# Gated cross-attention and a two-expert feed-forward on one Trainium2 core: the score stack in two row halves, copied by pairs of samples

**Profiler page.** The page is one execution under the profiler, slowest core; times in us unless marked ns, Lnnn a source line. Parts: engine busy times, 40 slices in busy tenths (PEclk is TensorE's granted clock), DMA queues, the critical chain, the costliest instruction groups (busy, mean ns, idle before and its releaser), DMA issues.

```text
span 361.2 us, 7960 instructions
## 1 busy us (share of the span) xinstructions
PE 281.3 (78%) x2934; PEld 208.4 (58%) x2934; DVE 245.5 (68%) x812; ACT 182.0 (50%) x341; POOL 119.4 (33%) x222
## 2 busy tenths in 40 slices
PE   0310737597795995965959998879999999999994
PEld 0100415365563663633637665558888988888774
DVE  6830845589395793872867886868888889768432
ACT  5476024376483772753845768835444453343230
POOL 3950322356153372531320223113151350530320
PEclk9999999899698796996987999969999999999999
DMA  6537461733717427636153000000101010010000
GB/s 173 130 93 150 109 138 29 153 87 87 143 24 135 104 55 158 132 67 141 25 131 81 6 5 5 2 0 2 31 0 31 1 31 29 0 31 31 2 29 29
DMA packets 35824, 23.54 MB, mean 65 GB/s; under 512 B 6786, under 2 KB 33610, under 8 KB 35786
## 3 DMA queue, kind: packets, MB, share of 16 engines
q1 hardware_dynamic: 35306, 23.03, 28.5%
q10 hardware_dynamic: 480, 0.02, 0.1%
HBM read 7.25 MB, written 2.10 MB: 26 GB/s over the span
## 4 chain that ended last, share of the span: by engine, by line
PE 34%; issue 17%; DMA 15%; DVE 12%; SPq 12%; POOL 7%; ACT 2%; DVEq 0%; POOLq 0%; ACTq 0%
DMA stack<-max_rows 13%; PE bank L863 7%; PE bank L809 6%; PE bank L774 6%; PE bank L796 6%; PE bank_max L894 4%; DVE negmax L1049 4%; SPq L329 4%; SPq L331 3%; SPq L326 3%; POOL rstd L490 2%; DMA X<-in_x_dram 2%; POOL x_part L494 2%; POOL base L506 1%; PE bank_max L783 1%
## 5 line engine op out<-in xcount | busy, mean ns | idle before, releaser
L1049 DVE TENSOR_REDUCE negmax<-bank 128x4 f32<-128x512 f32 x128 | 87.1, 684 | 66.6 <-PE bank L774 65.7
L597 ACT ACTIVATE probs<-bank 128x512 f32<-128x512 f32 x128 | 75.7, 595 | 76.6 <-PE bank L796 75.4
L796 PE MATMUL bank<-stack 128*128 128x128 bf16 x512 | 54.9, 235 | 28.5 <-DMA stack<-max_rows 27.9
L774 PE MATMUL bank<-stack 125*128 125x128 bf16 x512 | 57.5, 244 | 23.3 <-DMA stack<-part 21.6
L774 PEld LDWEIGHTS bank<-stack 125*128 125x128 bf16 x512 | 35.4, 107 | 44.4 <-DMA stack<-part 22.5
L809 PE MATMUL bank<-probs,vpad 128*32 128x128 f32 x1024 | 57.6, 300 | 1.4 <-issue 0.7
L796 PEld LDWEIGHTS bank<-stack 128*128 128x128 bf16 x512 | 35.8, 105 | 38.4 <-DMA stack<-max_rows 29.2
L863 PE MATMUL bank<-u_part,b_part 128*128 128x512 f32 x192 | 52.6, 402 | 0.1
L649 ACT ACTIVATE h<-bank,bi_col 128x512 f32<-128x512 f32 x32 | 22.0, 688 | 46.0 <-PE bank L863 46.0
L863 PEld LDWEIGHTS bank<-u_part,b_part 128*128 128x128 f32 x192 | 35.8, 190 | 8.7 <-ACT h L649 0.5
L894 PE MATMUL bank_max<-woT,hsum 128*128 128x128 f32 x256 | 30.7, 278 | 1.9 <-DVE hsum L1200 1.7
(11 more groups left out here) (117 smaller groups left out, 426.2 us busy)
## 6 DMA issues: line engine op xcount, KB each, us to landing
stack<-part SPq DMA_DIRECT2D x64, 128.0 KB
stack<-part SPq DMA_DIRECT2D x16, 256.0 KB
X<-in_x_dram SPq DMA_DIRECT2D x8, 256.0 KB, 5.3
kin<-in_ctx_dram SPq DMA_DIRECT2D x8, 256.0 KB, 6.8
V<-in_ctx_dram SPq DMA_DIRECT2D x8, 256.0 KB, 7.0
out_dram<-res SPq DMA_DIRECT2D x8, 256.0 KB, 2.3
stack<-bias_line SPq DMA_DIRECT2D x8, 48.0 KB
stack<-max_rows SPq DMA_DIRECT2D x16, 24.0 KB
```

The source lines that it names most:

```text
L597: act.activation(probs[:, i % 4, :], sc2[i % 2][:, :], ACT.Exp).then_inc(s_exp, 1)
L774: mm = pe.matmul(sc1[i % 2][:, j * 128:(j + 1) * 128], stack[0:MAX_ROW, s, h, q0:q0 + 128], stack[0:MAX_ROW, s, h, 512 + q0:640 + q0], sta ...
L796: mm = pe.matmul(sc2[i % 2][:, j * 128:(j + 1) * 128], stack[:, s, h, 512 + q0:640 + q0], stack[:, s, h, q0:q0 + 128], start=True, stop=True)
L1049: dve.tensor_reduce(negmax[:, p % 2, n % 2, c * G:(c + 1) * G], bank_cols(sc1[i % 2]), AX.X, ALU.max, negate=True).then_inc(s_max, 1)
```

**Timings so far.**

| what | value |
|---|---|
| runs of the kernel (3) | 361.8, 362.15, 365.38 us; median 362.15 |
| the profiled execution: from its first to its last instruction | 361.2 us |
| PE, DVE, ACT, POOL busy in it | 281.3, 245.5, 182.0, 119.4 us |
| chain that ended last: issue, transfers of the maxima | 17%, 13% of the span |
| moved by DMA | 23.54 MB in 35824 packets |

**Reference program.**

```python
x = x + tanh(g_xattn) * attention(ctx, layernorm(x), b, seq_len)
x = x + tanh(g_ffn) * ffn(layernorm(x), ...)

def attention(memory, query, b, seq_len):          # B=32, S=128, 16 heads, dh=8
    k_mem, v_mem = split(memory, 2, axis=2)
    logits = einsum('bhqd,bhkd->bhqk', Q * dh ** -0.5, Kh) + b
    logits = logits + MASK_VALUE * (1 - valid)      # keys from seq_len on are masked
    return einsum('bhqk,bhkd->bhqd', softmax(logits), Vh)

def ffn(h, ...):                                    # 8 experts, top 2, shared wi and wo, LoRA of rank 16
    top_v, top_i = top_k(softmax(h @ gate_w.T + gate_b), 2)
    out = sum over experts e of gate[e] * (relu(h @ wi.T + bi + lora_e(h)) @ wo.T + bo)
```

**Patch.** The stack has two row halves now. A half is 64 rows and holds 8 heads: row `64*a + 8*d + r`, with r = 0 to 5 the six products, r = 6 bias and mask, r = 7 the maximum (their three parts lie in the rows of d = 0 to 2, the rows of the other d hold zeros). Every row is written by some transfer; ahead of them only slot 0 is filled with ones (DVE and POOL, 2048 words a partition each), and the maximum's rows of each slot are cleared by a transfer. A score matmul contracts 64 rows; unit order `UNITS1` for pass 1 and `UNITS2` for pass 2 puts them on opposite halves at each step, and the new `scores` issues their matmuls alternately. Slots: 4. One transfer copies a product of a pair, queries and keys together, from 128 partitions to 16 rows of 8 heads (128 KB in runs of 256 columns), six a pair; bias, ones and cleared max rows are 128 KB a quad each, the maxima of a pair 64 KB. `max_to_stack` is issued by ACT. Pass 2 runs `LAG` = 5 samples behind pass 1 (4 before), so that it starts a pair at i = 1. `split_max` moves from DVE to POOL, at the head of POOL's step q, and `transpose_max` one unit later on PE. The prelude prepares 3 pairs from batches of 2 samples, with K and V loaded apart; K of these pairs is permuted by ACT, x normalised by DVE, the bias is made on POOL and placed by matmuls (`place_bias`, `copy_line`), two of the six products are issued by ACT; pass 1 waits for its pair, not for its quad. The weights have tiles of their own.

```diff
-TERM_STEP = 15
-BIAS_ROW = 120
-MAX_ROW = 125
+STEP = 8
+BIAS_ROW = 6
+MAX_ROW = 7
...
-    SLOTS = 3
+    SLOTS = 4
+    HP = H // 2
+    ROWS = 2 * DH
...
-        LEAD = 4
-        WEIGHTS_AT = PAIRS - LEAD + 1
-        BATCHES = [(0, 4), (4, 8), (8, 16), (16, 24), (24, B)]
+        LEAD = 3
+        LAG = 5
+        WEIGHTS_AT = PAIRS - LEAD
+        BATCHES = [(0, 2), (2, 4), (4, 8), (8, 12)] + [(n, n + 4) for n in range(12, B, 4)]
...
+        UNITS1 = (2, 0, 3, 1)
+        UNITS2 = (0, 2, 1, 3)
+
+        def score_rows(u):
+
+            a = 64 * (u // 2)
+            return slice(a, a + 64), 4 * (u % 2)
...
+        def products(p, r):
+
+            s, t, c0 = (p // 2) % SLOTS, (p // 2) % 2, 256 * (p % 2)
+            dst = stack[r:r + STEP * (ROWS - 1) + 1:STEP, s, :, :].rearrange("p h (s c) -> p h s c", s=2)
+            first, step = QPART[r], PARTS + KPART[r] - QPART[r]
+            return dst[:, :, :, c0:c0 + 256], part[:, t, first:first + step + 1:step, c0:c0 + 256]
...
+            def pair_to_stack(p, i):
+
+                sp.wait_ge((s_t1, s_t2, s_t3)[i], p + 1)
+                for r in residues(i)[0:1 if i == 1 and p < LEAD else None]:
+                    sp.dma_start(*products(p, r)).then_inc(s_stack[p % len(s_stack)], 16)
...
             load_k(0)
             load_x(1)
             load_k(1)
-            sp.dma_start(b_rows[:, :], b.rearrange("(o k) -> o k", o=1).to_broadcast([B, S])).then_inc(s_b, 16)
-            for Q in range(2, QUADS):
-                load_x(Q)
-            sp.wait_ge(s_bias, 6)
+            sp.wait_ge(s_pool_const, ZEROS)
+            sp.wait_ge(s_ones, 2)
+            clear_max(0)
+            load_x(2)
+            load_k(2)
+            load_x(3)
             for i in range(PARTS):
...
+                pair_to_stack(0, i)
+            bias_to_stack(0)
+            sp.wait_ge(s_pool_const, ONES_LINE)
+            fixed_rows(1)
+            load_k(3)
+            for i in range(PARTS):
+                pair_to_stack(1, i)
+            clear_max(1)
+            bias_to_stack(1)
+            for i in range(PARTS):
+                pair_to_stack(2, i)
+            load_v(0, 4)
+            load_x(4)
+            load_v(4, 12)
+
+            for q in range(PAIRS):
...
+                if LEAD <= q + 3 < PAIRS:
+                    if (q + 3) % 2 == 0:
+                        clear_max((q + 3) // 2)
+                        bias_to_stack((q + 3) // 2)
+                    for i in range(PARTS):
+                        pair_to_stack(q + 3, i)
+                if q in (0, 2):
+                    fixed_rows(2 + q // 2)
                 if q == 9:
                     load_weights()
...
+            def split_max(p):
...
+                pool.wait_ge(s_max, 2 * CH * (p + 1))
...
+                pool.tensor_copy(parts[:, :, :, 0, :], src).then_inc(s_msplit, 1)
+                pool.wait_ge(s_msplit, o + 1)
+                pool.tensor_tensor(rest_of, src, parts[:, :, :, 0, :], ALU.subtract).then_inc(s_msplit, 1)
+                pool.wait_ge(s_msplit, o + 2)
+                pool.tensor_copy(parts[:, :, :, 1, :], rest_of).then_inc(s_msplit, 1)
+                pool.wait_ge(s_msplit, o + 3)
+                pool.tensor_tensor(parts[:, :, :, 2, :], rest_of, parts[:, :, :, 1, :],
+                                   ALU.subtract).then_inc(s_msplit, 1)
...
             for q in range(PAIRS + 3):
+                if 0 <= q - 1 < PAIRS:
+                    split_max(q - 1)
...
+            def max_to_stack(p):
+                act.wait_ge(s_mTc, p + 1)
+                c0 = 256 * (p % 2)
+                act.dma_start(stack[MAX_ROW:MAX_ROW + STEP * (ROWS - 1) + 1:STEP, (p // 2) % SLOTS, :, c0:c0 + 256],
+                              max_rows[:, p % 2, :]).then_inc(s_maxrow[p % 4], 16)
...
+            permute_k(0)
+            first_part(0)
+            permute_k(1)
+            second_part(0)
+            share_of_copies(0)
+            copy_line(0)
...
                             if c == 3 and LEAD <= q + 3 < PAIRS:
                                 float_copy(q + 3)
+                            if c == 3 and 0 <= q - 1 < PAIRS:
+                                max_to_stack(q - 1)
...
                 for j in range(G):
-                    h = c * G + j
-                    mm = pe.matmul(sc1[i % 2][:, j * 128:(j + 1) * 128], stack[0:MAX_ROW, s, h, q0:q0 + 128],
-                                   stack[0:MAX_ROW, s, h, 512 + q0:640 + q0], start=True, stop=True)
-                mm.then_inc(s_sc1, 1)
+                    if first:
+                        (at, h0), q0 = score_rows(UNITS1[c]), (m % 4) * 128
+                        mm = pe.matmul(sc1[i % 2][:, j * 128:(j + 1) * 128], stack[at, s, h0 + j, q0:q0 + 128],
+                                       stack[at, s, h0 + j, 512 + q0:640 + q0], start=True, stop=True)
+                        if j == G - 1:
+                            mm.then_inc(s_sc1, 1)
+                    if second:
+                        (at, h0), q0, t = score_rows(UNITS2[c]), (n % 4) * 128, (n // 4) % SLOTS
+                        mm = pe.matmul(sc2[k % 2][:, j * 128:(j + 1) * 128], stack[at, t, h0 + j, 512 + q0:640 + q0],
+                                       stack[at, t, h0 + j, q0:q0 + 128], start=True, stop=True)
+                        if j == G - 1:
+                            mm.then_inc(s_sc2, 1)
...
                 for i in range(2):
-                    m, n = 2 * q + i, 2 * (q - 2) + i
+                    m, n = 2 * q + i, 2 * q + i - LAG
                     for c in range(CH):
-                        if 0 <= m < B:
-                            pass1(m, c)
                         if c == 3:
                             behind(CH * n)
-                        if 0 <= n < B:
-                            pass2(n, c)
+                        scores(m, n, c)
...
-            zero(0, 0)
-            zero(0, 1)
-            stats1(0)
-            variances1(0)
-            dve.wait_ge(s_seq, 32)
+            dve.memset(slot_words(0)[:, 0:2048], ONES).then_inc(s_ones, 1)
+            moments_of(0)
...
+            scale(0)
+            normalise(0)
+            moments_of(1)
+            first_rest(0)
```

More of the change, by code:

```diff
@@ L54, in flamingo @@
     UW = E * R + E
-    STACK_DMAS = 11
+    LINES = 2
     es = ExitStack()
@@ L568, in copy_weights, with permute_k @@
+            def permute_k(p):
+                act.wait_ge(s_kv[p], 16)
+                if p >= 2:
+                    act.wait_ge(s_qkT, p - 1)
+                for i in range(2):
+                    act.activation(kperm[:, p % 2, i, :].rearrange("p (a d h) -> p a d h", a=2, d=DH),
+                                   KV[:, 2 * p + i, 0:D].rearrange("p (a h d) -> p a d h", a=2, d=DH),
+                                   ACT.Copy).then_inc(s_kperm0, 1)
             def copy_weights(i):
@@ L589, in second_part @@
                 act.wait_ge(s_rest, p + 1)
-                act.activation(pair_cols(part[1], p), halves(rest), ACT.Copy).then_inc(s_t2, 1)
+                act.activation(pair_part(1, p), halves(rest[:, p % 2, :]), ACT.Copy).then_inc(s_t2, 1)
             def exps(n, c):
@@ L1044, in _ @@
-            scales1(2)
+            scale(0)
+            normalise(0)
+            moments_of(1)
+            first_rest(0)
+            scale(1)
+            normalise(1)
+            third_part(0)
+            first_rest(1)
+            moments_of(2)
+            third_part(1)
+            scale(2)
+            normalise(2)
+            moments_of(3)
+            first_rest(2)
+            third_part(2)
+            scale(3)
+            dve.memset(bias_line[:, 512 * LINES:].bitcast(F32), 0.0).then_inc(s_blank, 1)
```

609 lines of the change are left out of this document (319 added, 290 removed).

**Estimate beforehand.** PE was taken as the bound, with DVE close behind and periodic transfer stops halving its clock. The sum 18 + 12.8 + 7.3 + 106.6 + 145.3 + 2.8 = 292.8 us, plus 0.95, gave 293.8; range 280 to 316.

**Effect.** Faster: a run takes 16.4% less time than it did.

The changed kernel takes 307.89 us (median of 4 runs, 304.12 to 312.48) where the kernel before takes 363.51 us in the same comparison (4 runs). The ratio is 0.836, with a 95% interval of 0.830 to 0.843; ratios are of the executions within 1.5% of the fastest of their kernel, medians of all. A second series of the unchanged file gave 309.04 us against 362.78, ratio 0.850 (0.842 to 0.857). The prediction was 293.8 us, with a range of 280 to 316: the direction and the range hold. The time is some 10 us above the forecast even in the fastest run, and it lies outside the 281 to 303 us that had a chance of 0.58.

The account below looks back on a forecast made before the run.

Parts of the forecast that it names:

- 34.3 + 14 us: Loop: PE's eight transfer stops, 34.3 us, and its half-clock loss including the start of pass 2, 14 us, both go.
- of its 6.6 us most was that queue: Maxima's transfer: most of its 6.6 us from issue to use was waiting behind three products in SP's queue.
- May take all of the old 6.6 us and still be in time: Maxima's 64 KB transfer: pass 2 asks 7 us after the issue, so even 6.6 us costs PE nothing.
- from some 45 us to the end of pass 2: Sign to look for: PE's granted clock stays at 1.00 over this stretch.
- The packing: Score matmuls on opposite row halves overlap whole, saving 0.24 us a unit: 8.63 to 6.7 us a step before added costs.
- Rival (a): Packing gives nothing, the passes run one after the other: 14 us more, 308 us; chance 0.15.
- The pace of a step: Loop: four engines at 7.2 to 7.5 us interleave imperfectly, 8.2 us a step (7.5 to 8.9), 13 steps 106.6 us.
- port pair of DVE and GpSimd: POOL's four added split instructions could each hold a DVE update of X, some 0.5 us a pair; DVE left at 7.2.
- first unit of pass 1: Prelude: falls from 35.7 to 18 us, set by the landing of the first pair's last transfer; bounds 16 and 22.
- change-over with the later sample: End: change-over stays at 20.4 us, and the one sample more of pass 2 adds 2.8 us.
- The first steps: Loop start: DVE paces pass 1 alone, steps 0 and 1 at 6.4 us each, step 2 at 7.3.
- Rival (b): Loop: PE has gaps and its clock falls in half of the steps: 25 us more, 319 us; chance 0.08.

Follow-up runs that it names:

- Run 3: Changed kernel with pass 2 four samples behind pass 1 instead of five, placing of V moved along: 323.09 us, ratio 0.880 to the kernel before.
- run 4: The kernel before with only the maxima's transfer (`max_to_stack`) moved from SP to ACT: 357.59 us, ratio 0.987.
- first profile: Profiled execution of the changed kernel in its first series (median 307.89 us), with PE at half clock for 34 us; span 310.7 us.
- second profile: Profiled execution of the unaltered changed kernel in its second series (median 309.04 us), with PE at half clock for 10 us; span 302.9 us.
- run 12: Both passes on the same row half as in run 2, plus one burst of 40 full-row identity matmuls ahead of sample 8: 326.65 us, ratio 0.900.
- run 11: Changed kernel with DVE's maxima reductions reading only 64 of the 128 keys: 307.97 us, ratio 0.848 to the kernel before.
- run 5: Changed kernel with `split_max` moved back from POOL to DVE: 310.79 us, ratio 0.857 to the kernel before.
- run 8: Changed kernel without the loads of V, its padded tiles filled from K: 308.37 us, ratio 0.851 to the kernel before.
- Run 7: Changed kernel with DVE taking sample 0's maxima between its prelude steps and clearing the line of biases afterwards: 308.17 us, ratio 0.848.
- run 9: Changed kernel plus 112 unused full-row identity matmuls ahead of PE's waits, from sample 26 of pass 1 to the feed-forward's start: 307.21 us, ratio 0.845.
- run 2: Changed kernel with pass 1's units in pass 2's order, so both passes use the same row half: 393.93 us, ratio 1.086 to the kernel before.
- run 10: Both passes on the same row half as in run 2, plus four full-row identity matmuls ahead of each unit from sample 4: 453.02 us, ratio 1.247.
- run 6: Changed kernel with each unit's four pass 1 matmuls issued before the four of pass 2, still on opposite halves: 308.20 us, ratio 0.844.

**Why the prediction was right, and where its 10 us went.**

**The waits and the clock in the loop.** Right: 34.3 + 14 us were to go, and no transfer stands in PE's waits. Run 3 shows that 15.8 us of it hang on the later pass 2, run 4 that the place in the queue alone would have given 5 us. There the prediction had the reason wrong: "of its 6.6 us most was that queue" would have left some 3 us from ACT's issue to the use, and run 4 has 7.2. That the changed kernel's transfer of 64 KB to 16 rows lands after 3.5 to 4.0 us (medians of the two profiles) was not foreseen by this step, and no run separates its causes; the margin of 7 us made up for the error. "May take all of the old 6.6 us and still be in time" held for 15 of 16 transfers in the first profile and for all in the second; the one of 9.2 us cost 1.75 us and 10 us at half clock. The clock of 1.00 "from some 45 us to the end of pass 2" held from 49.8 to 159.0 us in the second profile, 7 us beyond the last unit of pass 1; pass 2 ends at 176.

**The packing.** Right, as a whole: 0.68 us a unit. PE has 7.4 us in a step (7.3 predicted). Rival (a), 14 us more, is what run 12 makes real: 1.0 us a step, 13 us for 13 steps. The drain at a change of tiling mode, for which the prediction quoted the Trainium skill, "TensorEngine Tiling (Array Packing)", "Key Properties", doesn't eat the gain: the change from half rows to V's matmuls stands in the 0.68 us at every unit.

**The pace of a step.** 8.2 was predicted, 13 steps 106.6 us; 106.8 were measured. That they agree to 0.2 us is in part luck: nine steps are faster (8.04), and the first, partly at the lower clock, and the last three are together 1.6 us above 4 x 8.2. The prediction has no term for either. DVE has 7.5 (7.2), ACT 7.3 with its issue (7.5), POOL 6.4 (7.2). The reason given, four engines that don't interleave perfectly, stands only in part: with a quarter less work for DVE (run 11) or 0.5 us more a step (run 5, 8.0 of 8.1 us busy) the step stays at 8.0 to 8.1. What sets it among PE, ACT and POOL wasn't tried. The split on POOL costs PE 1.4 us of waits in 4 pieces, where "up to 1 us late in 4 steps" was allowed. For the port pair of DVE and GpSimd the prediction named the Trainium skill, "SBUF — State Buffer", "Who interferes with whom"; DVE's updates of X take 368 ns each with the split on POOL and 349 with it on DVE (run 5), 389 before: 0.04 us a pair, no hold-up that counts.

**The terms that were mis-sized.** To the second profile's span of 302.9 us, against the sum of 292.8:

| term | predicted | measured | difference |
|---|---|---|---|
| first unit of pass 1 | 18 | 19.4 | +1.4 |
| step 0 | 6.4 | 9.9 | +3.5 |
| step 1 | 6.4 | 9.1 | +2.7 |
| step 2 | 7.3 | 7.2 | -0.1 |
| 13 steps | 106.6 | 106.8 | +0.2 |
| change-over with the later sample | 23.2 | 26.3 | +3.1 |
| feed-forward | 124.9 | 124.3 | -0.6 |

The first unit waits for none of its copies: those of pair 0 have landed by 17.0 us. PE transposes all three pairs of the prelude ahead of it, and the last of these waits until 18.75 for DVE's normalisation of pair 2. The prediction worked out the landing (18) and left PE's own order out.

The step that failed is "**The first steps**. Pass 1 alone is paced by DVE: 16 units [...] 6.4 us a pair": the 6.4 us were read where DVE had nothing but reductions. Here the prelude is cut short, and the same DVE still has two pairs' normalisation, remainders and statistics to do: it starts 4.6 us behind the first scores, and PE waits again in step 1. Two more stops lie in step 1: DVE's 1.66 us for a load of x, and 1.02 us of PE for K that POOL permutes (at 30.87). The load alone doesn't set the step: run 8 had it 0.8 us earlier at the same 9.1. With shorter reductions (run 11) the two steps lose 1.9 us of the 6.2, so DVE's pace is a part; how the rest divides stays open. Run 7 shows that DVE's work can't merely be put behind the maxima. PE runs at the lower clock in all of these steps, as it did in the first steps before; no run lifts it there, so whether a burst as in run 12 at the start would pay in the changed kernel is not known.

The change-over is 3.1 us longer, and 6.8 us of it are at half clock; run 9 takes 3 us less there at full clock, with its own matmuls in it.

The medians of the two series, 3 to 4 us above the time of this profiled execution (304.67), go with the clock: spans of 302.5, 302.9, 307.3 and 310.7 us at 0.989, 0.982, 0.955 and 0.945, without a change of the file. The forecast counted the tail at one level. Rival (b), the clock, thus came true for the most part in a place where it wasn't looked for, at 4 to 8 us where it was priced at 25. One small term is off as well: in every execution on record with both numbers a time lies 1.7 to 1.9 us above its span, where the prediction added 0.95.

**What to carry to other kernels.**

When a prelude is shortened, list for each engine what of it is still undone at the new start: the loop's first steps pay for it, and a pace read from the old start doesn't hold. Half-row matmuls of independent work run side by side on opposite halves, issued in turns or four and four; what counts is that the halves differ. And look at the spacing of matmuls, not only at the busy share or the clock column: a PE that is never idle can run a whole loop at half its pace (run 2), and there a single burst of full rows was worth a sixth of the time (run 12).

**What the runs showed of the hardware.**

- PE can stay at 1.2 GHz although it is never idle. In run 2 it had no pause from 44 to 234 us and kept the half pace throughout (0.106 us a matmul of 128 columns), with 64 of 128 rows in use in the score matmuls. With four full-row matmuls ahead of each unit it stayed there too, until 293 us (run 10). 2.0 us of full rows without a break (run 2, at 232.7) and 4.0 us (run 12, at 63.3) were followed by 2.4 GHz, and there it stayed in the loop with the same half-row matmuls. In the changed kernel, where the two passes together fill all rows, the matmuls of V take 0.65 us up to 48 us and 0.43 from 49.8 on. The Trainium skill, "TensorE: Matmul & The Clock Gate", "Part 1: The HAM clock gate", says that activity releases the throttle; run 2 had a busy PE for 190 us and no release. Why, these runs don't settle.
- The granted clock of the page doesn't show this state. It reads 1.00 in run 2 at half pace, and 0.50 only after a first fall. The first record of the clock in a trace is its rise, and the time ahead of it counts as full: 234.6 us in run 2, 293.1 in run 10, 66.7 in run 12, 60.1 in the kernel before and 58.3 in run 4, 45.9 to 51.2 in the rest. Wherever V's matmuls run on both sides of that record, their eight take 0.65 us ahead of it and 0.43 behind it (a unit that the record cuts lies between); their length and the spacing of the matmuls tell the state.
- A matmul on one row half can start ahead of three of 128 columns that were issued before it on the other (run 6).
- The same transfer of 64 KB landed after 2.0 to 9.2 us in one execution, 3.5 in the middle (first profile).
